# Statistics of x one group ahead, and query norm sums inside the next projection, in a fused attention and ternary FFN layer

**Profile.** How to read it: one execution, slowest core, us unless ns; L and a number is a source line. 1 busy time by engine, 2 the same in 40 slices (tenths; PEclk the granted TensorE clock), 3 DMA queues, 4 the chain that set the end, 5 groups by cost and what they waited for, 6 DMA issues and landing times.

```text
span 2021.8 us, 45397 instructions; the slowest of 8 cores (2008.0 to 2021.8 us)
## 1 busy us (share of the span) xinstructions
PE 1887.5 (93%) x15943; PEld 719.2 (36%) x16068; DVE 1041.1 (51%) x2054; ACT 1524.9 (75%) x1768; POOL 120.2 (6%) x178
## 2 busy tenths in 40 slices
PE   3999999999988999989999999999999999999995
PEld 1444444444433444433333333323332233233232
DVE  3565657566478888837566644333332333231325
ACT  1555555655534555589999999999999999999992
POOL 1011010101000000010000000000000000000000
PEclk8999999999999999999999999999999999999998
DMA  9898777777443666654333332333332332233222
GB/s 222 224 262 228 219 227 220 241 245 231 151 156 117 206 203 205 198 140 144 105 109 93 116 120 91 105 106 116 106 108 93 116 115 89 91 116 107 73 85 63
DMA packets 153635, 301.38 MB, mean 149 GB/s; under 512 B 16580, under 2 KB 69828, under 8 KB 150856
## 3 DMA queue, kind: packets, MB, share of 16 engines
q1 hardware_dynamic: 123208, 205.66, 33.4%
q0 software_dynamic: 30208, 92.81, 16.1%
HBM read 248.07 MB, written 58.74 MB: 152 GB/s over the span
## 4 chain that ended last, share of the span: by engine, by line
PE 58%; ACT 15%; DMA 9%; issue 8%; DVE 8%; DVEq 0%; ACTq 0%; POOL 0%; SPq 0%; POOLq 0%
ACT Pb L946 12%; PE psS L705 12%; PE pb L672 11%; PE pb L728 10%; PE pb L774 9%; DMA gt<-WfT 6%; PE pb L582 4%; PE pb L741 4%; PE pb L757 2%; PE psS L554 2%; DVE bst L969 2%; DMA gt<-WpT 2%; DVE pa L995 1%; ACT kab L849 1%; DVE kr L1001 1%
## 5 line engine op out<-in xcount | busy, mean ns | idle before, releaser
L946 ACT ACTIVATE Pb<-psS,bias 128x1024 bf16<-128x1024 f32 (+1 forms) x1056 | 1069.2, 1115 | 25.2 <-PE psS L707 23.1
L705 PE MATMUL psS<-Q_sb,Kr 64*128 64x512 bf16 (+11 forms) x1280 | 403.1, 343 | 30.6 <-ACT Pb L946 26.1
L707 PE MATMUL psS<-Q_sb,Kr 64*128 64x512 bf16 (+11 forms) x1280 | 406.3, 345 | 0.0
L728 PE MATMUL pb<-Pb,Vr 128*32 128x512 bf16 (+12 forms) x5120 | 326.0, 344 | 3.0 <-DVE ua L1166 3.0
L774 PE MATMUL pb<-Tp,hcol 128*128 128x512 fp8e4 x1024 | 299.4, 384 | 0.0
L705 PEld LDWEIGHTS psS<-Q_sb,Kr 64*128 64x128 bf16 x1280 | 103.6, 93 | 445.0 <-issue 444.6
L582 PE MATMUL pb<-Wv_sb,xnT 128*128 128x512 bf16 x995 | 235.0, 388 | 16.6 <-DMA Wv_sb<-Wv 14.6
L554 PE MATMUL psS<-xnT,Wk_sb 128*128 128x512 bf16 x1001 | 229.3, 379 | 5.6 <-DMA Wk_sb<-Wk_p 1.6
L1276 DVE TENSOR_TENSOR Pb<-Pb,masks 128x128 bf16<-128x128 bf16 (+1 forms) x288 | 60.2, 215 | 334.5 <-ACT Pb L946 332.7
L672 PE MATMUL pb<-xoT,wft 128*128 128x512 bf16 x994 | 224.4, 379 | 3.2 <-ACT kab L849 1.6
L741 PE MATMUL pb<-Pb,ones_b 128*32 128x512 bf16 (+13 forms) x2560 | 209.1, 339 | 0.0
(11 more groups left out here) (121 smaller groups left out, 1665.8 us busy)
## 6 DMA issues: line engine op xcount, KB each, us to landing
Kr<-K_dram SPq DMA_DIRECT2D x160, 256.0 KB, 2.9
Vr<-V_dram SPq DMA_DIRECT2D x160, 256.0 KB, 3.7
xt<-x_kv SPq DMA_DIRECT2D x64, 512.0 KB, 7.0
tab<-tabk SPq DMA_DIRECT2D x16, 1024.0 KB, 8.1
gt<-WfT POOLq DMA_DIRECT2D x32, 512.0 KB, 8.5
K_dram<-kr SPq DMA_DIRECT2D x64, 256.0 KB, 4.5
V_dram<-Vst SPq DMA_DIRECT2D x32, 512.0 KB, 8.0
gt<-WpT POOLq DMA_DIRECT2D x32, 512.0 KB, 7.0
```

The source lines that it names most:

```text
L705: e.matmul(b[:, off:off + width], Kr[0:64, k0:k0 + 128], Q_sb[0:64, qc + q0:qc + q0 + width], start=True, stop=True, skip_group_check=True)
L707: mm = e.matmul(b[:, 512 + off:512 + off + width], Kr[64:128, k0:k0 + 128], Q_sb[64:128, qc + q0:qc + q0 + width], start=True, stop=True, ...
L728: e.matmul(cv[c:c + 32, q0:q0 + width], Vr[:, v0_ + c:v0_ + c + 32], P[:, 512 * h + off:512 * h + off + width], start=first, stop=last, ti ...
L946: e.activation(out=Pb[n % NP][:].rearrange("p (h t) -> p h t", h=2)[:, :, 0:w], in_=psS[n % 2][:].rearrange("p (h t) -> p h t", h=2)[:, :, ...
```

**Old kernel.**

| | before |
|---|---|
| time, median of 3 (lowest to highest) | 2024.74 us (2022.78 to 2027.83) |
| time of the profiled execution | 2023.28 us |
| its span, slowest core (all cores) | 2021.8 us (2008.0 to 2021.8) |
| TensorE (PE) busy | 1887.5 us, 93% |
| ScalarE (ACT) busy | 1524.9 us, 75% |
| VectorE (DVE) busy | 1041.1 us, 51% |
| granted TensorE clock, mean of the cores | 0.987 to 0.991 |

**Computes.**

```python
xn = layernorm(x)                        # x: 2 x 8192 x 1024, f32, no weight, eps 1e-5
Q, K, V = xn @ Wq + bq, xn @ Wk + bk, xn @ Wv + bv
Q, K = rope(Q), rope(K)                  # even and odd columns rotated
attn = softmax(causal(Q K^T / 8))        # 16 heads of 64
s = (attn @ V) @ Wo + bo
h = gelu(xn @ absmean(W_fc).T)           # absmean: weights to -1, 0, 1 by the mean of |W|
g = silu(layernorm(h, ln_w, ln_b) @ absmean(W_proj).T)
y = x + s * g
```

**Change tried.** The statistics of x are taken a group further ahead: at the end of group g, tiles 0 and 1 of group g+2 between the third and fourth rotation of K, tiles 2 and 3 after the fourth; only group 1 is taken in group 0. The maximum of the key norms goes behind the first two normalisations. In the query stage the norm sums of two neighbouring projections (say 0 and 1) were issued at the end of the next one (2); now they are issued half way through the one after that (3).

```diff
--- before.py
+++ after.py
@@ -569,6 +569,10 @@
                     c = fc * D + 256 * p + 128 * ab
                     mm = e.matmul(banks[ab], Wq_sb[:, c:c + 128], xoT3[:, fc, 512 * s:512 * (s + 1)],
                                   start=(fc == 0), stop=(fc == 7))
+                if ab == 0 and u >= NK + 3 and p in (1, 3):
+                    if s and p == 3:
+                        e.wait_ge(s_uq, 2 * s)
+                    norms(u - 3, qu)
             mm.then_inc(s_k, 1)
 
         def project_v(g, sub):
@@ -629,12 +633,6 @@
                 project_q(s, p)
                 if u == NK:
                     norms(NK - 2, ku)
-                elif p == 0:
-                    norms(u - 2, qu)
-                elif p == 2:
-                    if s:
-                        e.wait_ge(s_uq, 2 * s)
-                    norms(u - 2, qu)
                 if s == 1 and p == 0:
                     e.wait_ge(s_gd, 1)
                     e.wait_ge(s_uk, 2 * NG)
@@ -959,8 +957,8 @@
     def vector_program(e):
         e.wait_ge(s_const, 2)
 
-        def stats(g):
-            for sub in range(4):
+        def stats(g, subs):
+            for sub in subs:
                 w = 4 * g + sub
                 e.wait_ge(q_x[sub], 16 * (g + 1))
                 if w >= 4:
@@ -1050,25 +1048,29 @@
             e.wait_ge(s_pn, hc + 1)
             e.tensor_sub(Tp[:, hc * D:(hc + 1) * D], ta[:], tb[:], saturate=False).then_inc(s_pt, 1)
 
-        stats(0)
+        stats(0, range(4))
         for sub in range(4):
             normalise(0, sub)
         for g in range(NG):
             more = g + 1 < NG
-            if more:
-                stats(g + 1)
             rotate_k(g, 0)
-            if g:
-                max_k(g - 1)
+            if g == 0:
+                stats(1, range(4))
             if more:
                 normalise(g + 1, 0)
                 normalise(g + 1, 1)
+            if g:
+                max_k(g - 1)
             rotate_k(g, 1)
             if more:
                 normalise(g + 1, 2)
                 normalise(g + 1, 3)
             rotate_k(g, 2)
+            if g + 2 < NG:
+                stats(g + 2, (0, 1))
             rotate_k(g, 3)
+            if g + 2 < NG:
+                stats(g + 2, (2, 3))
         e.wait_ge(s_gabs, 64)
         e.reduce_sum(gs2[:], gsum[:].rearrange("p (w j) -> p w j", w=2), axis=AXX).then_inc(s_gd, 1)
         w6 = wb6[:].rearrange("p (c w k) -> p w c k", w=2, k=3)
```

**Forecast.** TensorE was taken to set the pace in K and V projection, stalled once a group by VectorE; 19.2 + 4.2 + 10.3 = 33.7 us, all on the path, gave 1991 us, range 1981 to 2006.

**After the run.** Faster: a run takes 1.4% less time than it did.

| | before | after |
|---|---|---|
| time, median of 4 (lowest to highest) | 2026.28 us (2022.78 to 2030.77) | 2003.24 us (2000.87 to 2005.29) |
| ratio to before, 95% interval | | 0.9864 [0.9826, 0.9902] |
| time of the profiled execution | 2023.28 us | 2005.29 us |
| its span, slowest core (all cores) | 2021.8 us (2008.0 to 2021.8) | 2003.8 us (1995.6 to 2003.8) |
| TensorE busy | 93% | 95% |

The work of every engine is the same; what went is idle time of TensorE.

What follows compares the result with a forecast made beforehand.

Steps and rivals of the forecast that it cites:

- All of the 19.2 us of stalls comes off: K and V projection: TensorE's 13 stalls for late normalised tiles, 60 to 490 us, vanish entirely, gaining 19.2 us.
- No other wait of TensorE there is near that size.: K and V projection: beside the 19.2 us of stalls for late transposes, TensorE has no wait of similar size.
- More than 4.83 us earlier, twice the stall, so it is enough: Start of a K/V group: first normalisation comes over 4.83 us earlier, twice the 2.19 us stall, with statistics finished before.
- 4.2 us of clock, most of it comes back: Three 70 us stretches at granted clock 0.98, blamed on stalls, cost 4.2 us together; most was to return.
- 10.3 us in the query stage, nearly all: Query stage: seven norm sums wait 10.3 us for squares; moved into the next projection's middle, nearly all comes off.
- The maxima cost TensorE nothing: K and V groups: key maxima moved behind the normalisations cost TensorE nothing.
- The way to slower, x arriving late: K/V groups: statistics wanting late x earlier block VectorE before rotations, some 2.5 us in 15 groups, 2050 us; slower 0.03.

**Why the direction was right and the size too large.**

**The main cause.** The gain is idle time of TensorE taken away in two places, and each was measured alone. With the statistics moved alone (maximum and query norm sums left where they were) the kernel took 2007.88 us, ratio 0.9917: the transposes no longer wait for normalised tiles (12.0 to 20.6 us by core before, at most 0.7 then), and the stage of K and V fell from a median of 523.2 us to 505.0. With the query norm sums moved alone it took 2018.54 us, ratio 0.9964: the stage of the queries fell from 71.5 us to 63.7. The two shares, 0.8% and 0.4%, add up to 1.2%, beside 1.4% [1.0, 1.7] for the whole (1.1% by its medians).

**"All of the 19.2 us of stalls comes off": the step that failed.** The forecast put TensorE's waits for normalised tiles down to the 4.83 us of statistics ahead of VectorE's normalisation, and took their whole 19.2 us as gain. The waits did go, on every core from 60 us on, but they were not worth 19.2 us, for two reasons. First, 19.2 us was the figure of one core, the slowest of one execution: from 60 to 490 us the eight cores waited 11.0 to 19.2 us, the median core 15. Second, part came back under another name (next paragraph), because two causes stood in the same wait. The chain of waits of the kernel before showed a transfer at its head: ScalarE stood at a sum of FFN weights that had not landed, copied the fourth K projection late, and so VectorE rotated and began its statistics late. With that one sum moved behind the copy in the kernel before, and nothing else, the waits for tiles were 8.2 to 10.3 us by core (12.0 to 20.6 before, from 60 to 555 us), the stage of K and V fell from 523.2 us to 516.8, and the kernel was already faster, 2014.44 us, ratio 0.9948 [0.9927, 0.9969]. The two gains do not add. In the changed kernel the same move of the sum brought nothing that the runs resolve: K and V took 506.2 us with it, and 510.7, 508.4 and 505.0 in three kernels that have the statistics moved and the sum in its place.

**"No other wait of TensorE there is near that size."** That was so while the statistics stood in front. Once they were gone the same lateness came out one link earlier, as waits for K banks (PSUM banks with a K projection that ScalarE has not copied yet): 4.1 to 10.4 us by core, 1.5 to 4.4 before. On the slowest core of each kernel the two kinds together went from 22.1 us to 10.4; for the median core from 17.7 to 6.6, so 11.1 came off, and the stage of K and V got 12.5 us shorter. Most of it lies behind 200 us, of the waits about two thirds: there the waits for tiles of 5.8 to 12.1 us by core left 0.0 to 2.3 us of bank waits, and groups that took 30.9 us or more mostly took 30.3. From 60 to 200 us less was won: 5.1 to 9.7 us of tile waits and 1.5 to 4.4 of bank waits gave way to 4.1 to 8.1 us of bank waits. The query weights were loading there, with the transfers 90 to 95% busy. With that load moved from the third to the ninth group of the changed kernel, the early bank waits fell to 1.5 us at most and the loss appeared, smaller, at the new place (31.0 to 35.4 us from the ninth group to the tenth); the kernel took 1997.51 us, beside 2000.84 for a changed kernel with the load in its place, a difference that the ratios (0.9867 [0.9852, 0.9882] and 0.9884 [0.9867, 0.9901]) do not resolve. The Trainium skill ("DMA: Bandwidth & Descriptors", Queues, rings and completion order) says that each DMA engine shares its time between the queues that have work for it, packet by packet. No run here shows these turns, and the landing times do not settle it: from 60 to 200 us the weight tiles took 7.6 to 10.1 us to land (median of each core) after the change and 6.9 to 9.5 before.

**"More than 4.83 us earlier, twice the stall, so it is enough": enough, but by less.** In one group of each kernel, near 210 us on the slowest core, the first two normalisations end 10.3 us after the group's first K projection begins (203.69 to 214.01 us) and 13.6 before (204.92 to 218.53), so 3.3 us earlier, 0.84 of it by the maximum. Half of the statistics, 2.47 us, still ends just ahead of the first rotation. After the change both normalisations end half a microsecond before the transposes start, and from 60 us on the waits for tiles are 0.0 us on all cores.

**"4.2 us of clock, most of it comes back": not on the chip as a whole.** On the core the forecast was read from, three stretches of 70 us had a granted clock of 0.98; on the slowest core after, one does. The other cores had none to two such stretches before, and after the change all but one have one at 0.98 or 0.95, from 130 to 200 us. Counted from 60 to 550 us over all cores it is nine stretches at 0.98 before, and five at 0.98 and two at 0.95 after: no less. For the median core, 12.5 us of stage against 11.1 us of waits leave 1.4 us for everything else, the clock included. Between the slowest core before and the slowest after, 16.5 us of stage against 11.7 us of waits leave 4.8, and there the clock can have a part; but they are different cores. The forecast read its clock rows from the core that was slowest and made a term of what that core alone had.

**"10.3 us in the query stage, nearly all": 7.3 us of waits came off, and less of the stage.** The waits of the norm sums for squares fell from 10.3 us in 7 to 3.0 in 2. The last two of the moved norm sums still wait, 0.90 and 2.08 us. The stage itself got 7.8 us shorter on the slowest core, but 6.1 on the median core (71.5 us to 65.3): six of the eight cores had a granted clock of 0.97 in it and took 65.0 to 65.6 us, the two at 1.00 took 63.7. Before, two cores stood at 0.98 there, and with the norm sums moved alone one at 0.97; why it is six in the changed kernel is not shown.

**"The maxima cost TensorE nothing": right.** Behind the first normalisations or in front of them, the key maximum made no difference that the runs resolve. With the maximum put back in front of the first normalisation the changed kernel took 2000.84 us, ratio 0.9884 [0.9867, 0.9901], and waits for tiles stayed at 0.4 us or less.

**The way to slower, x arriving late: it did not come.** VectorE's waits for x fell from 21.4 us to 8.1 on the slowest core. The forecast took the 21.4 us as a sign that x is late in every group, which was a misreading: all eight waits lie in the first 37 us, while the first two groups load, and from 60 us on that core had none, nor had the slowest core after. (Its price, 2.5 us in each of 15 groups, comes to 2062 us, or 2052 with the gain in the queries kept, and not to 2050.)

**The sum.** 33.7 us were forecast; the medians moved 23.0, the profiled spans 18.0. Of the 18.0 on the slowest core, 16.5 came from K and V and 7.8 from the queries, 0.5 from an earlier start, and 6.8 were lost behind them, from the first FFN matmul on, where the slowest core after had a granted clock of 0.98 from 630 to 1100 us and the slowest before 1.00 and 0.99; kernels with and without the change show such scatter alike (1396.6 to 1405.7 us for this stretch).

**What to carry to other kernels.**

A wait carries the name of its last link, not of its cause: before all of it is credited to the work that stands directly ahead, the chain of one or two instances should be followed to its head, and if a transfer stands there, part of the wait can come back under another name once the link is removed. Waits and clock are to be read from all cores: the slowest core of one execution had 19.2 us of a wait that cost the median core 15, and clock losses that did not go but turned up on other cores. In an in-order queue, an optional piece of work that waits for a transfer (here a sum of weights) belongs behind the copies that free a bank, not ahead of them; that single move was worth half a per cent of the kernel before, and nothing that the runs resolve once the statistics were moved. The Trainium skill ("Perfetto Trace Analysis", Per-engine timelines, Tensor Engine Instruction) calls ScalarE, VectorE and GpSimd strictly in order; the trace agrees for ScalarE, which stood at the late sum for up to 5.8 us with the copy behind it.

**What the runs showed of the hardware.**

With its waits gone, TensorE did a group of K and V in 30.28 to 30.31 us on every core, group after group, while the transfers were 75 to 90% busy (the last group aside); so transfers at that load did not slow its matmuls, only what waited for them. A load of 2 MB that no engine waited for (24.0 us to landing on the slowest core) cost the group in which it ran up to 7.8 us (38.1 us for 30.3). The weight tile that GpSimd's queue loads right behind it took 22.6 us to land on that core (10.1 in the median of 60 to 200 us), and the first weight sum of that group waited 3.9 to 7.0 us by core for it. With the load put into the ninth group, that sum waited at most 1 us in the third group and 1.5 to 5.6 us in the ninth, and the cost went there.
